# Graph attention on 8 cores: guards moved to units 2 to 7, six compares and part of the tail on GpSimd

### What does this kernel compute?

```python
# x (8, 2048, 256) f32; adj (8, 2048, 2048) int, here 0 or 1; H = 4 heads of HO = 64
h = einsum('bnd,hde->bhne', x, W)
e_src = einsum('bhne,hte->bhtn', h, a_src)
e_dst = einsum('bhne,hte->bhtn', h, a_dst)
weight = sum over t of (adj == t + 1) * (e_src[:, :, t, :, None] + e_dst[:, :, t, None, :])
weight = where(adj == 0, -1e9, leaky_relu(weight, 0.01))
out = relu(softmax(weight) @ h + bias) + h
out = (out - mean) / sqrt(var + 1e-6) * gamma + beta    # over the 64 features of a head
x = layernorm(x + heads side by side)                   # over 256 features, eps 1e-5
```

### What does the change do?

Looks, guards and the second `largest` go to units 2 to 6, mostly between the two pairs of masks of a unit. The output statistics of the first half go from behind unit 7 to between its masks. In units 5, 6 and 7 GpSimd makes the fourth compare of chunks 1 and 3, each pair behind the `head_apply` three units earlier; ScalarE makes 14 of 16 there. Masks of those units and the reload of their score row wait for GpSimd too. In the tail GpSimd applies the last head's normalisation to four of eight tiles, output statistics are taken in one piece a tile, and ScalarE and VectorE scale five and three tiles of the second half in place of six and two.

```diff
+POOL_UNITS = (5, 6, 7)
+POOL_CHUNKS = (1, 3)
...
+                if n - SCORE_ROWS in POOL_UNITS:
+                    sp.wait_ge(u_pool, 2 * POOL_UNITS.index(n - SCORE_ROWS) + 2)
...
-            store(y_last, 1, HT + 4, 2)
-            store(y_done, 3, HT + 6, 2)
+            store(y_last, 1, HT + 4, 3)
+            store(y_done, 3, HT + 7, 1)
...
+            def compare(n, q):
+
+                h, k = ORDER[n][1], 4 * n + q
+                if q == POOL_CHUNKS[0]:
+                    pool.wait_ge(dneg_set, 1)
+                    pool.wait_ge(sB_in[n], 16)
+                pool.wait_ge(gl_done, k + 1 - U_SLOTS)
+                G.tensor_scalar(Us[:, q, :, 3].bitcast(U8), sB[:, n % SCORE_ROWS, :], dneg[:, h, 4 * q + 3:4 * q + 4], float(EDGE),
+                                ALU.is_gt, ALU.mult).then_inc(u_pool, 1)
+
             for n in range(UNITS - 1):
                 head_apply(n)
+                if n + 3 in POOL_UNITS:
+                    for q in POOL_CHUNKS:
+                        compare(n + 3, q)
+            shape = [P, 4, HO]
+            pool.wait_ge(lnt, 1)
+            v, y = hx[:, HT:HT + 4, H - 1, 0:HO], xr[:, HT:HT + 4, (H - 1) * HO:H * HO]
+            chain(G.tensor_tensor(v, v, mvh[:, 0:4, 0:1].to_broadcast(shape), ALU.subtract))
+            chain(G.tensor_tensor(v, v, rsh[:, 0:4].unsqueeze(2).to_broadcast(shape), ALU.mult))
+            chain(G.tensor_tensor(v, v, gammaB[:, (H - 1) * HO:H * HO].unsqueeze(1).to_broadcast(shape), ALU.mult))
+            G.tensor_tensor(y, y, v, ALU.add).then_inc(res, 1)
...
-                for c in range(4):
+                for c in range(3 if n in POOL_UNITS and q in POOL_CHUNKS else 4):
...
                 dve.wait_ge(u_done, k + w)
+                if n in POOL_UNITS:
+                    dve.wait_ge(u_pool, 2 * POOL_UNITS.index(n) + q // 2 + 1)
...
-            largest(2, HT, HT)
             dve.wait_ge(exp_done, 3)
 
             for n in range(1, UNITS):
                 masks(n, 0)
                 if n == 1:
-                    look(1)
-                if n == 2:
+                    V.tensor_scalar(dneg[:], sd[:, :, 1, :], -1.0, None, ALU.mult).then_inc(dneg_set, 1)
+                if 2 <= n <= 4:
+                    look(n - 1)
+                if n == 4:
+                    look(4)
+                if n == 5:
+                    largest(2, HT, HT)
+                    look(5)
+                    look(6)
+                if n == 6:
                     score_guard()
-                    look(2)
-                    look(3)
-                masks(n, 2)
-                if n == 2:
-                    look(4)
-                    look(5)
-                if n == 3:
-                    look(6)
                     look(7)
                     edge_guard()
+                if n == 7:
+                    dve.wait_ge(res, 4)
+                    out_stats(0, 0, HT)
+                    out_variance(0, HT, mv, var2, 1)
+                masks(n, 2)
                 if n >= 2:
                     head_factors(n - 2)
                 unit(n - 1)
                 head_stats(n - 1)
-            dve.wait_ge(res, 4)
-            out_stats(0, 0, HT, 0, slice(0, D))
+            out_factors(0, 0, HT, mv, rs2, std2, 1)
             head_factors(6)
-            out_variance(0, HT, 1, mv, var2, 1)
...
+            evacuate(n, 0, 4)
+            last_stats(0, 4, 1)
+            evacuate(n, 4, 4)
+            last_factors(0, 4, 1).then_inc(lnt, 1)
+            last_stats(4, 4, 2)
+            for t in range(4, 8):
+                v = hx[:, HT + t, h, 0:HO]
+                last = V.scalar_tensor_tensor(v, v, mvh[:, t, 0:1], g_last, ALU.subtract, ALU.mult)
+            chain(last)
+            chain(last_factors(4, 4, 2))
+            dve.wait_ge(res, 7)
+            for t in range(4, 8):
+                y = xr[:, HT + t, h * HO:(h + 1) * HO]
+                last = V.scalar_tensor_tensor(y, hx[:, HT + t, h, 0:HO], rsh[:, t:t + 1], y, ALU.mult, ALU.add)
+            chain(last)
+            dve.wait_ge(res, 8)
+            out_stats(1, 0, 4)
+            out_variance(0, 4, mvt, vart, 1)
+            out_stats(1, 4, 4)
+            out_factors(1, 0, 4, mvt, rst, stdt, 1)
+            out_variance(4, 4, mvt, vart, 2)
+            out_factors(1, 4, 4, mvt, rst, stdt, 2)
             dve.wait_ge(nm_done, 3)
-            for t in range(4, 6):
+            for t in range(4, 7):
```

More of the change, by code:

```diff
@@ L11 @@
 U32 = mybir.dt.uint32
+U8 = mybir.dt.uint8
 I32 = mybir.dt.int32
@@ L19 @@
 EDGE4 = 0x38383838
+EDGE = 0x38
 NOT_EDGE4 = 0xC7C7C7C7
@@ L140, in fast_pass @@
         dpos = sb("dpos", [P, H, TILES])
+        dneg = sb("dneg", [P, H, TILES])
         Bx = sb("Bx", [P, 2, H, TILES])
@@ L149, in fast_pass @@
         rs1 = sb("rs1", [P, UNITS, HT])
-        st2 = sb("st2", [P, HT, 12])
+        st2 = sb("st2", [P, HT, 6])
         mv = sb("mv", [P, HT, 2])
@@ L210, in fast_pass @@
         u_done = sem("u_done")
+        u_pool = sem("u_pool")
+        dneg_set = sem("dneg_set")
         gl_done = sem("gl_done")
@@ L226, in fast_pass @@
         y_last = sem("y_last")
+        lnt = sem("lnt")
         v_step = sem("v_step")
@@ L441, in _ @@
             head_deviation(5)
+            deviation(mv[:, :, 1], rs2[:], var2, std2, 1, epsO)
             head_deviation(6)
-            deviation(mv[:, :, 1], rs2[:], var2, std2, 1, epsO)
+            normalise(0, 0, 6, rs2, 1)
             deviation(mvh[:, 0:4, 1], rsh[:, 0:4], varh, stdh, 1, epsH)
-            normalise(0, 0, 6, rs2, 1)
+            normalise(0, 6, 2, rs2, 1).then_inc(y_done, 1)
+            deviation(mvh[:, 4:8, 1], rsh[:, 4:8], varh, stdh, 2, epsH)
             deviation(mvt[:, 0:4, 1], rst[:, 0:4], vart, stdt, 1, epsO)
-            normalise(0, 6, 2, rs2, 1).then_inc(y_done, 1)
-            normalise(1, 0, 4, rst, 2).then_inc(y_done, 1)
-            deviation(mvh[:, 4:8, 1], rsh[:, 4:8], varh, stdh, 2, epsH)
+            normalise(1, 0, 3, rst, 2)
             deviation(mvt[:, 4:8, 1], rst[:, 4:8], vart, stdt, 2, epsO)
-            normalise(1, 6, 2, rst, 3).then_inc(y_done, 1)
+            normalise(1, 3, 1, rst, 2).then_inc(y_done, 1)
+            normalise(1, 7, 1, rst, 3).then_inc(y_done, 1)
         @block.tensor
@@ L691, in head_factors, with out_stats, out_variance @@
                 V.reciprocal(rs1[:, n], rs1[:, n]).then_inc(ln1, 1)
-            def out_stats(half, t0, nt, i, cols):
+            def out_stats(half, t0, nt):
                 for t in range(t0, t0 + nt):
-                    last = V.bn_stats(st2[:, t, 6 * i:6 * i + 6], xr[:, half * HT + t, cols])
+                    last = V.bn_stats(st2[:, t, :], xr[:, half * HT + t, :])
                 chain(last)
-            def out_variance(t0, nt, parts, m, var_sem, value):
+            def out_variance(t0, nt, m, var_sem, value):
                 for t in range(t0, t0 + nt):
-                    last = V.bn_aggr(m[:, t, :], st2[:, t, 0:6 * parts])
+                    last = V.bn_aggr(m[:, t, :], st2[:, t, :])
                 last.then_inc(var_sem, 1)
@@ L848, in _, with last_stats @@
                 head_stats(n - 1)
-            dve.wait_ge(res, 4)
-            out_stats(0, 0, HT, 0, slice(0, D))
+            out_factors(0, 0, HT, mv, rs2, std2, 1)
             head_factors(6)
-            out_variance(0, HT, 1, mv, var2, 1)
             n, h = UNITS - 1, H - 1
             g_last = gammaB[:, h * HO:(h + 1) * HO]
[L856 to L860, removed]
+            def last_stats(t0, nt, value):
@@ L861, in _ @@
                 finish(n, t0, nt)
-                if g == 0:
-                    out_factors(0, 0, HT, mv, rs2, std2, 1)
-                for t in ts:
+                for t in range(t0, t0 + nt):
                     last = V.bn_stats(st[:, t, :], hx[:, HT + t, h, 0:HO])
                 chain(last)
-                for t in ts:
+                for t in range(t0, t0 + nt):
                     last = V.bn_aggr(mvh[:, t, :], st[:, t, :])
                 last.then_inc(varh, 1)
-                dve.wait_ge(varh, g + 1)
@@ L871, in _ @@
[L871 to L888, removed]
+                dve.wait_ge(varh, value)
+            def last_factors(t0, nt, value):
+                dve.wait_ge(stdh, value)
+                return V.reciprocal(rsh[:, t0:t0 + nt], rsh[:, t0:t0 + nt])
```

### What did one profiled run look like?

How to read it: one execution, slowest core, us unless ns; L and a number is a source line. 1 busy time by engine, 2 the same in 40 slices (tenths; PEclk the granted TensorE clock), 3 DMA queues, 4 the chain that set the end, 5 groups by cost and what they waited for, 6 DMA issues and landing times.

```text
span 241.2 us, 8076 instructions; the slowest of 8 cores (235.8 to 241.2 us)
## 1 busy us (share of the span) xinstructions
PE 190.7 (79%) x3602; PEld 179.8 (75%) x3602; DVE 190.1 (79%) x402; ACT 186.1 (77%) x176; POOL 140.4 (58%) x110
## 2 busy tenths in 40 slices
PE   8999899759949892999699799899996969860000
PEld 8697666649949892999699799899996969850000
DVE  1123846999989999999999999969819966999970
ACT  2489986999999999936999199999999993005620
POOL 1030009899999999899999999507103920755000
PEclk9966868875886888688688888888898899997555
DMA  5999999920567589964800200000000000000432
GB/s 131 266 133 66 72 88 86 145 54 3 37 54 56 39 173 114 96 55 106 226 22 3 90 3 5 3 3 5 3 3 3 4 3 5 3 3 1 153 126 82
DMA packets 7961, 15.20 MB, mean 63 GB/s; under 512 B 624, under 2 KB 5488, under 8 KB 7920
## 3 DMA queue, kind: packets, MB, share of 16 engines
q0 software_dynamic: 1152, 4.19, 23.6%
q1 hardware_dynamic: 6624, 10.16, 17.3%
q10 hardware_dynamic: 144, 0.26, 0.3%
HBM read 25.04 MB, written 2.16 MB: 113 GB/s over the span
## 4 chain that ended last, share of the span: by engine, by line
DVE 41%; ACT 26%; PE 21%; issue 6%; POOL 3%; ACTq 0%; DVEq 0%; POOLq 0%
ACT Us L405 26%; DVE Lm L628 7%; PE acc L492 6%; DVE seen L634 5%; DVE Gm L627 4%; PE acc L473 3%; PE acc L548 3%; PE acc L457 3%; DVE st L696 2%; PE acc L481 2%; DVE st L682 2%; DVE hx L664 2%; PE acc L556 2%; DVE acc L651 2%; DVE acc L661 2%
## 5 line engine op out<-in xcount | busy, mean ns | idle before, releaser
L405 ACT ACTIVATE Us<-sB,dpos 128x1024 fp8e4<-128x1024 f32 x128 | 167.9, 1443 | 13.5 <-DVE Lm L628 10.7
L559 PE MATMUL acc<-Xh,Lm 128*128 128x65 f16 x768 | 112.6, 204 | 0.0
L561 PE MATMUL acc<-Xh,Lm 128*128 128x65 f16 x768 | 112.2, 203 | 0.0
L548 PE MATMUL acc<-Xh,Gm 128*128 128x130 f16 x512 | 76.2, 247 | 15.0 <-issue 9.7
L561 PEld LDWEIGHTS acc<-Xh,Lm 128*128 128x128 fp8e4 x768 | 80.9, 105 | 0.0
L559 PEld LDWEIGHTS acc<-Xh,Lm 128*128 128x128 fp8e4 x768 | 79.7, 104 | 0.0
L551 PE MATMUL acc<-Xh,Gm 128*128 128x65 f16 x512 | 70.9, 199 | 6.6 <-DVE Lm L628 6.6
L553 PE MATMUL acc<-Xh,Gm 128*128 128x65 f16 x512 | 70.8, 200 | 0.0
L548 PEld LDWEIGHTS acc<-Xh,Gm 128*128 128x128 fp8e4 x512 | 56.4, 111 | 15.9 <-issue 14.1
L551 PEld LDWEIGHTS acc<-Xh,Gm 128*128 128x128 fp8e4 x512 | 52.0, 102 | 7.3 <-DVE Lm L628 7.2
L627 DVE TENSOR_TENSOR Gm<-Us,Mt 128x2048 uint32<-128x2048 uint32 (+1 forms) x18 | 41.3, 2295 | 14.1 <-ACT Us L405 14.0
(11 more groups left out here) (117 smaller groups left out, 230.7 us busy)
## 6 DMA issues: line engine op xcount, KB each, us to landing
Mt<-adj_cols POOLq DMA_DIRECT2D x8, 512.0 KB, 15.3
sB<-score_rows SPq DMA_DIRECT2D x6, 512.0 KB, 9.4
xT<-x_cols SPq DMA_DIRECT2D x4, 512.0 KB, 8.9
xT<-x SPq DMA_DIRECT2D x2, 1024.0 KB, 10.2
out<-xT SPq DMA_DIRECT2D x1, 1024.0 KB, 5.0
out<-xT SPq DMA_DIRECT2D x1, 512.0 KB, 4.0
out<-xT SPq DMA_DIRECT2D x2, 256.0 KB, 2.4
wc<-w_cols ACTq DMA_DIRECT2D x1, 256.0 KB, 3.8
```

What stands on the lines that cost most here:

```text
L405: last = nc.scalar.activation(Us[:, q, :, c], sB[:, n % SCORE_ROWS, :], ACT.Relu, bias=dpos[:, h, 4 * q + c:4 * q + c + 1], scale=BIG, sat ...
L548: nc.tensor.matmul(acc[:, bank, g:g + PAIR], upper, v[:, 0:PAIR], start=first, stop=False, skip_group_check=True)
L559: nc.tensor.matmul(acc[:, bank, l:l + E1], lower, v[:, PAIR:PAIR + E1], start=False, stop=False, skip_group_check=True)
L561: last = nc.tensor.matmul(acc[:, bank, l:l + E1], lower, v[:, PAIR + E1:2 * PAIR], start=False, stop=final, skip_group_check=True)
```

### How fast was the old version?

| what | value |
| --- | --- |
| median of 3 runs | 241.98 us (241.52 to 242.78) |
| the profiled execution | 242.96 us, span 241.2 us on its slowest core |
| TensorE busy | 190.7 us (79%) |
| VectorE busy | 190.1 us (79%) |
| ScalarE busy | 186.1 us (77%) |
| GpSimd busy | 140.4 us (58%) |
| largest share of the chain that ended last, by line | ScalarE `Us` L405, 26% |

### Did it help?

Run time went up by 4.0%.

The changed kernel took 251.95 us (median of 4 runs, 250.66 to 252.76), the kernel before in the same rounds 242.38 us. The ratio is 1.0395, with a 95% interval of 1.0339 to 1.045: slower by 4%, where 2.5% faster was forecast. The profiled execution has a span of 251.0 us on its slowest core, core 2. Both profiles are of a core of a pair that ran at a lower granted clock (0.79 before, 0.77 after); the cores at 0.85 and above took 246.9 to 247.5 us after and all but one of them 235.8 to 236.9 us before, so the loss is there too.

The account below looks back on a forecast made before the run. The prediction took VectorE as the limit in units 2 to 4 and ScalarE in units 5 to 7. Last masks 2 us earlier and a tail 4 us shorter gave 242.0 - 2 - 4 = 236.0 us, range 231.5 to 241.5.

Parts of the forecast that it names:

- The guards' new places: VectorE, units 5 to 7: about 4.4, 5.3 and 3.3 us of guards and statistics now stand there.
- GpSimd as the new link before the masks: Units 5 to 7: compares follow a 6.1 us application; masks wait about 4 us, then 1.5 to 3 us.
- The compare's duration: GpSimd, units 5 to 7: one compare estimated at 1.3 us, from 0.64 us for 520 columns.
- strongest way to the other side: GpSimd compares take 4 us or more, units from 5 on wait: 244 us; slower side's chance 0.11.
- Unit 5's start: Masks of unit 5 wait about 4 us for GpSimd, late from two earlier applications.
- The front's gain: Units 2 to 4: the change removes ScalarE's two waits for masks, 5.21 and 5.53 us (10.7 us).
- ScalarE's relief: Units 5 to 7: six compares fewer on ScalarE (7.9 us), yet a period near 20 to 22 us, no shorter.
- The tail: After the last masks: 3.3 us of statistics off VectorE's chain, four tiles' scaling to GpSimd; 4 us less.

Follow-up runs that it names:

- the run with six forms: The changed kernel with its six GpSimd compares replaced by six forms of one operation on 1024 float32 columns, run once: 245.94 us.

### Why was the prediction wrong?

The main cause: the six compares on GpSimd, in the place where they were put, made the kernel slow. With all compares back on ScalarE and everything else of the change kept, it took 234.05 us, 3.2% less than the kernel before (239.77 us on that chip); with them it was 3.95% slower (on the first chip, so the two are compared as ratios). They cost about 7 points, some 17 us. In the trace it is mainly VectorE's three waits ahead of the first masks of units 5, 6 and 7 (5.27, 4.79 and 6.28 us, 16.3 us in all, and 17.6 to 20.0 us on the other cores). Each of those masks also took 3.07 in place of 2.28 us beside the unit's second compare; but in units 6 and 7 it took 2.9 and 3.05 us with ScalarE's compares too, beside an application, so only a part of that is the compares' own.

The loss takes compares and guards together. The six compares put alone into the kernel before made it 2.0% slower (244.37 us, interval 1.3 to 2.6%). The guards' new places and the tail alone made it 3.2% faster. Both together made it 3.95% slower, as each unit then goes through application, compare, masks and guards in one row.

- **GpSimd as the new link before the masks: right.** The prediction said that GpSimd makes its compares behind a head's application, 6.1 us after the factors, where VectorE has only 5.9 us of work to do, so that masks wait. The trace has the chain: factors at 168.6, application until 174.9, compare until 178.9, mask at 179.06. With only the order of the two changed the kernel took 239.62 us, the same as before within its interval (0.994 to 1.0018), and the waits in units 6 and 7 vanished. So the place is about 4 of the 7 points; the other 3 stay when the compares stand ahead of the application.
- **The compare's duration: the step that failed most.** It was estimated at 1.3 us by scaling a multiply and add of 520 columns (0.64 us) to 1024. It took 4.0 us. The scaling in width was sound, as an add and multiply of 1024 columns took 1.12 us when it was put in a compare's place; the change of operation was not, as a comparison of the same width took 3.71 us. Three times 2.7 us, one for each wait, is an estimate of 8.1 us of the 16 us between 236.0 and 251.95. The prediction named a compare of 4 us as its strongest way to the other side, but gave the whole slower side a chance of 0.11.
- **What a slower compare costs was underrated too.** With 4 us compares the prediction still counted on the earlier gains and came to 244 us, a fifth of the measured loss (2.0 of 9.6 us). The compare is on the cycle of each unit, in front of guards: from unit 5's first mask to unit 6's it is mask pair 5.2, guards 4.7, mask pair 4.4, application 6.4, compare 4.2 us with what stands between, 24.9 us in a row with nothing beside it that would shorten it. From unit 6 to unit 7 it is 26.6 us, as the application there takes 8.0 us: it adds a second head's beta, which the prediction left out. Each had been counted as 20 to 22 us.
- **Unit 5's start: GpSimd's backlog was missed.** The prediction put a wait of about 4 us ahead of unit 5's masks, for two earlier applications, and last masks 2 us earlier than before. GpSimd in fact worked almost without a gap: from 46 us on its program runs through to the end of the first compare, at 154.0 us on the slowest core, and in the kernel before the third of its three applications in a row had ended only at 154.3 us. VectorE was ready for unit 5 at a median of 143.4 us over the eight cores, against 147.9 us before, but its masks began at 150.5 us, 2.6 us later than before. So GpSimd took back all that the front had won.
- **The front's gain: half a miss.** The prediction said that the change takes away ScalarE's two waits of 5.21 and 5.53 us by moving looks off VectorE. Over the eight cores these waits fell from 10.3 to 10.9 us to between 1.1 and 6.9 us, but of 10.7 us only 4.5 us (median) reached VectorE ahead of unit 5, and 2.2 us on the slowest core. VectorE's work there fell by 7.8 us, but it then waited for TensorE in unit 2, 8.25 us in one piece on the slowest core. On six of the eight cores TensorE had itself waited 2.1 to 4.1 us for GpSimd's operands of the next head (0.7 to 2.1 us before); on the two others the trace has no such wait, and what held TensorE there stays open.
- **ScalarE's relief was worth nothing, as the prediction had it.** A unit took 18.5 instead of 21 us on ScalarE, and ScalarE then waited 8.52 and 6.28 us for slots.
- **The tail: right, a little large.** From the last mask to the end it took 35.5 us before (205.7 to 241.2) and 32.4 us after (218.6 to 251.0), 3.1 us less where 4 us had been put (2.8 us by the medians of the eight cores). One new wait took part of it: VectorE waits 1.62 us for the last square root, which stands behind three normalisations in ScalarE's order.
- **The guards' new places: good without the compares.** They and the tail are the 3.2% gain of the kernel with ScalarE's compares. How the gain divides was not run apart. The traces give an estimate, from medians over eight cores: against the run with the compares alone, which has the old front and tail on the same chip, VectorE is ready for unit 5 3.3 us earlier (144.5 against 147.8 us) and the tail is 4.5 us shorter (31.5 against 36.0 us). The two periods behind unit 5 are together 40.2 against 38.6 us in the kernel before, so the guards there cost about 1.6 us once the masks come in time.

### What carries over to other kernels?

Price an operation moved to another engine by a row of that engine doing the same operation, not a cheaper one scaled in width; if there is no row, give the price a wide range. Then ask what stands ahead of it in that engine's order: 4 us behind an application that is as long as the others' whole slack lands on every unit. The same 4 us ahead of it cost 4 points less here, but still 3 points more than leaving the work on ScalarE. An engine that gets less to do gains only up to the next limit, here TensorE and then GpSimd's own unbroken program. And read a wait on all cores before building on it: the wait of 5.06 us that ScalarE kept on the slowest core is at most 2.4 us on the seven others.

### What did the runs show of the hardware?

GpSimd's compare took 3.7 us for 1024 float32 columns with packed output and 4.0 us into every fourth byte, an add and multiply of that width 1.12 us: a factor of 3.3 for the operation with packed output, at 3.6 to 3.9 ns against 1.1 ns a column. The Trainium skill ("GPSIMD Engine Reference", "3.1 Elementwise — side-by-side cycle accounting") puts a body with at most two operations at 1.03 cycles an element; at 1.2 GHz, the clock in that page's "1. Specifications", that is an estimate of 0.88 us for 1024. The add and multiply comes near it (1.12 us). The same page of the Trainium skill ("7. Performance pitfalls for Q7 kernels", on kernels written for GpSimd's own cores) has comparing bodies at 2.03 cycles an element and at 1.03 when unrolled twice, an estimate of 1.7 and 0.9 us; the compare of this kernel is far from both, and the measurement decides.

The two engines got in each other's way unevenly. Where VectorE's mask had begun just ahead (151.95 against 151.98, in the run with six forms), GpSimd's compare took 7.95 us, close to 3.7 us of its own plus the 4.5 us of both masks (151.95 to 156.45). Where GpSimd's second compare had begun just ahead (its pair ran from 174.88 for 7.97 us, the mask began at 179.06), the mask took 3.07 us, only 0.8 us longer, and the compare still 4.0 us. The Trainium skill ("SBUF — State Buffer", "Who interferes with whom") says that a VectorE instruction with two inputs in SBUF, as these masks are, contends with a GpSimd instruction that reads SBUF, and that the order of issue decides who blocks. Both cases agree with the order of issue. They differ in how long the later one was held: through both masks in the first; in the second the mask ended 3.2 us into a compare of 4.0 us, so it was not held for the whole of it.
